# Three score buffers, eight probability buffers, one value bank and one shared bench in a causal-attention layer

**Profile.** How to read it: one execution, slowest core, us unless ns; L and a number is a source line. 1 busy time by engine, 2 the same in 40 slices (tenths; PEclk the granted TensorE clock), 3 DMA queues, 4 the chain that set the end, 5 groups by cost and what they waited for, 6 DMA issues and landing times.

```text
span 386.0 us, 10380 instructions
## 1 busy us (share of the span) xinstructions
PE 344.9 (89%) x4309; PEld 177.5 (46%) x4309; DVE 221.3 (57%) x780; ACT 286.0 (74%) x329; POOL 68.4 (18%) x115
## 2 busy tenths in 40 slices
PE   4856779798999699999999989999999999999883
PEld 3532434344454454464445534554454445345453
DVE  3797394796439777738763677334413442532463
ACT  1057598899979189959996899789888977996400
POOL 6213132113111202111201220102102201010210
PEclk9996889999999989999999999999999999999998
DMA  6100000000000000000000000000000000000000
GB/s 213 47 2 0 3 2 4 2 2 3 2 2 3 15 3 2 4 0 17 3 3 2 15 3 2 2 16 3 2 3 17 2 2 0 16 2 2 16 0 15
DMA packets 4262, 4.30 MB, mean 11 GB/s; under 512 B 784, under 2 KB 3216, under 8 KB 4208
## 3 DMA queue, kind: packets, MB, share of 16 engines
q1 hardware_dynamic: 4208, 3.55, 3.0%
HBM read 2.50 MB, written 1.05 MB: 9 GB/s over the span
## 4 chain that ended last, share of the span: by engine, by line
PE 66%; ACT 12%; issue 10%; DVE 7%; POOL 3%; DMA 1%; SPq 1%; POOLq 0%; ACTq 0%; DVEq 0%
PE mixed L647 28%; PE scores L631 18%; ACT probs L369 10%; PE bench L487 4%; PE bench L496 4%; PE bench L431 3%; PE bench L401 3%; POOL probs L722 2%; PE bench L489 2%; DMA xs<-x 1%; PE bench L470 1%; PE bench L407 1%; PE bench L460 1%; ACT parts L346 1%; PE bench L394 1%
## 5 line engine op out<-in xcount | busy, mean ns | idle before, releaser
L369 ACT ACTIVATE probs<-scores 128x1024 f32<-128x1024 f32 (+1 forms) x288 | 263.4, 978 | 53.9 <-PE scores L631 51.2
L647 PE MATMUL mixed<-probs,va 128*18 128x256 f32 (+1 forms) x2304 | 148.2, 376 | 3.7 <-POOL probs L722 3.6
L631 PE MATMUL scores<-qa,ka 64*128 64x256 bf16 (+1 forms) x1152 | 100.3, 271 | 18.8 <-ACT probs L369 10.9
L647 PEld LDWEIGHTS mixed<-probs,va 128*18 128x18 f32 x2304 | 54.4, 98 | 61.1 <-issue 29.8
L631 PEld LDWEIGHTS scores<-qa,ka 64*128 64x128 bf16 x1152 | 36.7, 94 | 85.9 <-ACT probs L369 55.0
L722 POOL TENSOR_SCALAR_AFFINE_SELECT probs<-probs 128x512 f32<-128x512 f32 x64 | 42.0, 674 | 183.2 <-ACT probs L369 182.9
L1088 DVE TENSOR_SCALAR hid<-bench,wib_s 128x256 f32<-128x256 f32 x28 | 12.3, 479 | 36.4 <-PE bench L489 36.4
L680 POOL TENSOR_TENSOR rs<-ve,half 128x2 f32<-128x2 f32 x21 | 14.9, 712 | 100.3 <-DVE ve L1032 100.1
L505 PE MATMUL mixed<-rm_rows,ident_b 128*128 128x256 bf16 x92 | 15.2, 314 | 5.7 <-POOL future L697 2.4
L431 PE MATMUL bench<-ident_b,parts 128*128 128x128 bf16 x224 | 18.5, 229 | 0.7 <-DVE qa L881 0.5
L487 PE MATMUL bench<-hT,wi_s 128*128 128x256 f32 x56 | 18.1, 405 | 0.0
(11 more groups left out here) (169 smaller groups left out, 330.6 us busy)
## 6 DMA issues: line engine op xcount, KB each, us to landing
xs<-x SPq DMA_DIRECT2D x4, 256.0 KB, 5.1
y<-out_s SPq DMA_DIRECT2D x7, 128.0 KB, 1.8
bias_s<-bias SPq DMA_DIRECT2D x1, 340.0 KB, 4.1
wi_s<-wi SPq DMA_DIRECT2D x1, 256.0 KB, 4.7
wff_s<-wo_ff SPq DMA_DIRECT2D x1, 256.0 KB, 4.0
wqkv_s<-wqkv SPq DMA_DIRECT2D x1, 192.0 KB, 2.8
oa<-lora_b SPq DMA_DIRECT2D x3, 64.0 KB, 4.2
y<-out_s SPq DMA_DIRECT2D x2, 64.0 KB, 1.6
```

The lines of the kernel that those rows point to most:

```text
L369: act.activation(probs[n % NB][:, :, 0:used], scores[n % RING][:, :, 0:used], ACT.Exp, scale=SCALE)\
L631: mm = pe.matmul(scores[n % RING][:, bank, col:col + w], ka[lo:lo + HR, pair, kt * P:(kt + 1) * P], qa[lo:lo + HR, pair, q:q + w], start=T ...
L647: mm = pe.matmul(mixed[r.bank][32 * hd:32 * hd + GV, r.q_from[j]:r.q_from[j] + w], va[:, kt, r.g, hd, :], probs[n % NB][:, bank, col:col + w],
```

**Starting point.**

| | before |
|---|---|
| median of 3 runs (lowest to highest) | 388.9 us (387.2 to 391.99) |
| profiled execution: its own time, its span | 387.83 us, 386.0 us |
| mean granted TensorE clock, share of full speed | 0.975 |
| PE busy | 344.9 us (89%) |
| ACT busy | 286.0 us (74%) |
| DVE busy | 221.3 us (57%) |
| POOL busy | 68.4 us (18%) |
| chain that ended last | PE 66%, ACT 12%, issue 10%, DVE 7%, POOL 3% |
| ACT exponential (L369), 288 of them | 263.4 us, mean 978 ns |
| PE values (L647), 2304 matmuls | 148.2 us |
| PE scores (L631), 1152 matmuls | 100.3 us |
| PE turnings (L431); projections (L401) | 18.5 us; 10.8 us |
| PE hidden layer (L487, L489); output (L496) | 18.1 us, 10.7 us; 15.7 us |
| DVE copy of a half-piece (L1166), 16 of them | 6.7 us, mean 420 ns |

**Reference program.**

```python
x = x + layernorm(attention(layernorm(x)))      # q, k, v = h @ W.T + b; rope(q), rope(k)
                                                # softmax(mask(q k^T / sqrt(8))) v, then @ Wo.T + bo
x = x + layernorm(ffn(layernorm(x)))
# ffn(h): e = argmax(h @ gate_W.T + gate_b)
#         relu(h @ wi.T + wi_b + (h @ lora_A[e].T) @ lora_B[e].T) @ wo.T + wo_b
```

**Modification.**

`RING` (score sets) goes from 2 to 3 and takes six PSUM banks; `NB` (buffers of probabilities) from 6 to 8. Both halves of a piece's values now share one bank, so a half begins only when the half before it has been copied out. One bench is left for projection, turning and epilogue; each stage waits until the stage that last used it has been read. (The second piece's projection alone uses the last score bank, before scores need it.) The orders of all four engines are new; only their beginnings are shown, PE's up to the first B and some letters on.

```diff
-RING = 2
-NB = 6
+RING = 3
+NB = 8
...
-SPLIT = 3
...
     "PE":
-        "01001WW1WWWWTTTTWWWBSSSSVSSVSTSTVTVTBSSFSFSVSSFVSSVSSVSTSTVSTSTSVFSBSSVSVSFSSVSVSSVFSVSESVSSVSTS"
+        "00011FFWWTWWW1TTTFBSSWWWSTSWTSSTSVVTSBSSSFVSFVSSSTVVFSSSTSVVSTSVSTSSVFBFSSVSSTVSTVTVSSSESVESSVSS"
...
     "DVE":
-        "NN010N01G01GF1NGGGGTGBGGGGVGTVTBFFGGFFGGGVGTTFBVFGGGGGGFEVLTEFETEBEVEEEFEEEVFGGGGGGFETFETVETETBF"
+        "N010N0GG10FGGF1GGGGTFGG1FBTGGGTBFVGFGFVNGFGTVFGGTBFGGFGVTLEEGTGEVBEGFFEEEEVEGGEGEGENEEVFFFGTGTT"
...
     "ACT":
-        "GGGTTTXXGGXXXGXXTXTXXXXXXGGXXXGXXTXXTXXXXXXXXXXGGXXGXXXXXXTXXXXTXXXXXXXXXXXXXXXXXXXXXXXXXXXXXXGX"
+        "GGGTTTGGGXXTXXXXXTGGXXXXXGXTXXXXXXXTXXGGXXXGXTXXXTXXXXXXXXXXXXXXXXXXGXXXXXXXXXXXXXXXXXXXXXXXXXXX"
...
-        mixed = [ctx.enter_context(nc.psum_tensor(f"mixed{c}", [P, BANK], F32)) for c in range(2)]
-        bench = [ctx.enter_context(nc.psum_tensor(f"bench{c}", [P, BANK], F32)) for c in range(2)]
+        mixed_all = ctx.enter_context(nc.psum_tensor("mixed", [P, BANK], F32))
+        mixed = [mixed_all[:, 2 * P * c:2 * P * (c + 1)] for c in range(2)]
         score_banks = [s[:, b, :] for s in scores for b in range(2)]
+        bench = [ctx.enter_context(nc.psum_tensor("bench", [P, BANK], F32)), score_banks[5]]
+        hidden_banks = [bench[0], score_banks[4], score_banks[5], mixed_all]
...
+        emptied = {}
+        def take(b):
+            if b in emptied:
+                nc.tensor.wait_ge(*emptied[b])
+            return bench[b]
+        def take_again(b, own):
+            return bench[b] if emptied[b] == own else take(b)
...
         def f_pe(i):
-            if i == 2:
-                pe.wait_ge(fd[0].sem, fd[0].at(0, "v"))
-            if i > 1:
-                wait_rows(pe, i - 1, 3)
+            m = take(b)
+            emptied[b] = (fd_.sem, fd_.at(turn, "xnT"))
...
         def t_pe(i):
-                if 0 < i < SPLIT and k >= 2:
-                    wait_rows(pe, i, k - 2)
-                elif i >= SPLIT and k:
-                    wait_rows(pe, i, k - 1)
...
+                if i:
+                    take(0)
+                    emptied[0] = (out_act if by_scalar(i, k) else out_dve, rows_by(by_scalar(i, k), i, k))
...
         def e_pe(j):
+            def turn(*, after, out):
+                own = (ed.sem, ed.at(j, after))
+                pe.wait_ge(*own)
+                m = take_again(0, own)
+                emptied[0] = (ed.sem, ed.at(j, out))
+                return m
...
-            pe.wait_ge(ed.sem, ed.at(j, "y"))
+            m = turn(after="y", out="yT")
...
         def all_scores():
                     if n >= RING:
                         pe.wait_ge(probs_ready, n - RING + 1)
+                    if n == 2:
+                        pe.wait_ge(fd[1].sem, fd[1].at(0, "v"))
...
         def all_values():
-                    if r.begins and r.p:
-                        pe.wait_ge(mixed_out, 2 * (r.p - 1) + r.bank + 1)
+                    if r.opens:
+                        pe.wait_ge(fd[r.p % 2].sem, fd[r.p % 2].at(r.p // 2, "v"))
+                    if r.begins and r.n:
+                        pe.wait_ge(mixed_out, 2 * r.p + r.bank)
```

More of the change, by code:

```diff
@@ new lines @@
+        "TSSVESSVSFSVSSVSVSSBESSSEVVVSSSEVESSSVVSSSEVSSSEEVVSSSEVVSSSFVFSSVFSSSTVSSTVSTVTVSSSEBSSSEVVSSTS"
+        "SVTSSVVSSSTVEVESSSTVSSVESSESSSVVSSSEVSSSEESVVESSSVVSSSEVESSVVSSSBFVSSSVVESSSEVSSVVESSSEVSSSESVEE"
+        "SSSFVSSVESSVSSVESSVSSEVSSFVSSTVVSSSTVSFVSSSFVSSFVVSSTVSSSTVESSBESSSVVVSSSTVTSSSVVTSSSVVESSSESSVV"
+        "SSSESSVVSSEESSSVVSSESSVESVESSVTSSSVVSSVVSSSEVESSSVVVESSSEVSSSESSVVSSSEEBSSSEVVSSSEVESSVVSSSVVSSV"
+        "SSEVSSEVSSSVVESSSESSVVSSSESSVEESSSVVSSSEVSSEVESSVVSSSVVSSVSSEVESSSVSSVVESSSESSVSESSSVEESSSVVVVV",
@@ L115 @@
     "DVE":
-        "NN010N01G01GF1NGGGGTGBGGGGVGTVTBFFGGFFGGGVGTTFBVFGGGGGGFEVLTEFETEBEVEEEFEEEVFGGGGGGFETFETVETETBF"
-        "EFGGGGFETFETEEGTGVTEFEEEEEEFGBGGGVFEFEETGTGTETEEEEFVEEEEEFGEGGEGEFBEEVEGTGTETEEEEEEETVEEEEEEEEEB"
-        "EEVEEEEEEEEEEEEEVEEEEEEEEEEEEEV",
+        "N010N0GG10FGGF1GGGGTFGG1FBGTGGGTBFVGFGFVNGFGTVFGGTBFGGFGVTLEEGTGEVBEGFFEEEEVEGGEGEGENEEVFFFGTGTT"
+        "TBGEGEVTETEFTEEETEEGGEVEEEEEBEFEVEEEEEEEFGEEGGEGEFVTFETFGFGFETGTBEGGGEVTETTEEGEGEEEEEVTEEEEEEEEB"
+        "EEEEVEEEEEEEEEEEEEVEEEEEEEEEEEV",
@@ L119 @@
     "ACT":
-        "GGGTTTXXGGXXXGXXTXTXXXXXXGGXXXGXXTXXTXXXXXXXXXXGGXXGXXXXXXTXXXXTXXXXXXXXXXXXXXXXXXXXXXXXXXXXXXGX"
-        "XXXXXXXXXXXXXXXXXXXXXXXGXXXXXXXXXXXXXXXXXXXXXXXXXXXXXXXXXXXGXXXXXXXXXXXXXXXXXXXXXXXXXXXXXXXXXXXX"
-        "XXXGXXXXXXXXXXXXXXXXXXXXXXXXXXXXXXXXXXXXXXXXXXXXXXXXXXXXXXXXXXXXXXXXXXXXXXXXXXXXXXXXXXXXXXXXXXXX"
+        "GGGTTTGGGXXTXXXXXTGGXXXXXGXTXXXXXXXTXXGGXXXGXTXXXTXXXXXXXXXXXXXXXXXXXXXXXGXXXXXXXXXXXXXXXXXXXXXX"
+        "XGXXXXXXXXXXXXXXXXXXXXXXXXXXXXXXXXXXXXXXXXXXXXXXXXXXXXXXXXXXXXXXXXXXXXXXXXXXXGXXXXXXXXXXXXXXXXXX"
@@ L123 @@
+        "XXXXXXGXXXXXXXXXXXXXXXXXXXXXXXXXXXXXXXXXXXXXXXXXXXXXXXXXXXXXXXXXXXXXXXXXXXXXXXXXXXXXXXXXXXXXXXXX"
         "XXXXXXXXXXXXXXXXXXXXXXXXX",
     "POOL":
-        "NNNMMMMMMMMMMMMMMMMMMMMMMEMMEMMMMMMMMEEMMEMMMMEMMEMMEMMEMMEEMMMMEMMEEMMMMEEEMMMMEEEMMEMM",
+        "NMMMMMMMMMMNMMMMMMMMMMEMMEMMMMMEMMMMMNEEMMMMEMMEMEMMMEMMEEMMMMMMEMMEEMMMEMEEMMEMMEEMMEMM",
 }
@@ L254, in turned_at @@
         def turned_at(i, k):
-            return (score_banks[k] if i == 0 else bench[1 - k % 2 if i < SPLIT else 0][:, :]).bitcast(BF16)
+            return (score_banks[k] if i == 0 else bench[0][:, :]).bitcast(BF16)
         def turned_to(i, k):
@@ L378, in _ @@
             for f in (2, 3):
-                act.activation(hid[:, f, :], mixed[f - 2][:, 0:2 * P], ACT.Relu,
+                act.activation(hid[:, f, :], hidden_banks[f][:, 0:2 * P], ACT.Relu,
                                bias=wib_s[:, f:f + 1]).then_inc(ta.sem, 1)
+        emptied = {}
[5 more added lines that the diff above has]
+            return bench[b] if emptied[b] == own else take(b)
         def f_pe(i):
             pe, fd_, fp_, turn = nc.tensor, fd[i % 2], fp[i % 2], i // 2
-            m, xn, xnT = bench[1 if i == 1 else 0], xn_[:, i % 2, :, :], xnT_[:, i % 2, :]
-            if i == 2:
-                pe.wait_ge(fd[0].sem, fd[0].at(0, "v"))
-            if i > 1:
-                wait_rows(pe, i - 1, 3)
+            b, xn, xnT = 1 if i == 1 else 0, xn_[:, i % 2, :, :], xnT_[:, i % 2, :]
+            m = take(b)
+            emptied[b] = (fd_.sem, fd_.at(turn, "xnT"))
             pe.wait_ge(fd_.sem, fd_.at(turn, "xb"))
@@ L399, in f_pe @@
             pe.wait_ge(fd_.sem, fd_.at(turn, "xnT"))
+            m = take_again(b, (fd_.sem, fd_.at(turn, "xnT")))
+            emptied[b] = (fd_.sem, fd_.at(turn, "qkb"))
             for t in range(2):
@@ L405, in f_pe @@
             pe.wait_ge(fd_.sem, fd_.at(turn, "qkb"))
+            m = take_again(b, (fd_.sem, fd_.at(turn, "qkb")))
+            emptied[b] = (fd_.sem, fd_.at(turn, "v"))
             for t in range(2):
@@ L436, in e_pe @@
         def e_pe(j):
-            pe, m = nc.tensor, bench[1]
-            cols = 2 * j * P
+            pe, cols = nc.tensor, 2 * j * P
+            def turn(*, after, out):
[4 more added lines that the diff above has]
+                return m
             if j == 0:
                 pe.wait_ge(w2_in, 8 * 16)
-                wait_rows(pe, SPLIT - 1, 2)
-            else:
-                pe.wait_ge(ed.sem, ed.at(j - 1, "fb"))
+            m = take(0)
+            emptied[0] = (ed.sem, ed.at(j, "y"))
             pe.wait_ge(mixed_out, 2 * (j + 1))
@@ L457, in e_pe @@
             yield
-            pe.wait_ge(ed.sem, ed.at(j, "yT"))
+            m = turn(after="yT", out="ab")
             for t in range(2):
@@ L462, in e_pe @@
             yield
-            pe.wait_ge(ed.sem, ed.at(j, "hb"))
+            m = turn(after="hb", out="hT")
             for t in range(2):
@@ L467, in e_pe @@
             yield
-            pe.wait_ge(ed.sem, ed.at(j, "hT"))
+            m = turn(after="hT", out="lg")
             for t in range(2):
@@ L472, in e_pe @@
             yield
-            pe.wait_ge(ed.sem, ed.at(j, "u3"))
+            m = turn(after="u3", out="umT")
             for k in range(2):
@@ L479, in e_pe @@
             yield
-            pe.wait_ge(ed.sem, ed.at(j, "umT"))
             if j == 0:
@@ L483, in e_pe @@
             for f in range(FC):
+                if f % 2 == 0:
+                    m = turn(after=("umT", "h1")[f // 2], out=("h1", "h3")[f // 2])
                 hidden, half_bank = slice(f * P, (f + 1) * P), m[:, 2 * P * (f % 2):2 * P * (f % 2 + 1)]
-                if f == 2:
-                    pe.wait_ge(ed.sem, ed.at(j, "h1"))
                 pe.matmul(half_bank, wi_s[:, hidden], hT[:, :], start=True, stop=False)
@@ L492, in e_pe @@
                     yield
-            pe.wait_ge(ed.sem, ed.at(j, "h3"))
+            m = turn(after="h3", out="fb")
             for t in range(2):
@@ L515, in tail_pe @@
         def tail_pe():
-            pe, j, (s0, s1, s2, s3) = nc.tensor, NP - 1, score_banks
```

(23 more changed lines are left out.)

**Outcome.** The edit saved 8.0% of the run time.

The change made the kernel faster: 359.09 us (356.8 to 360.16, four runs) against 390.24 us (387.2 to 391.99, four runs), a ratio of 0.920 with a 95% interval of 0.912 to 0.928. The range of the prediction, 364 to 388 us, does not hold it. The profiled execution took 359.6 us, its span is 357.8 us.

A forecast was written before the change was run, and what follows sets the result against it. PE and ACT were taken to share the limit, with PE's own work as a floor of 294 us. 388.9 - 18 (waits regained) + 3 (sharing) + 1 (head) gave about 375 us, range 364 to 388.

The forecast's parts named there:

- the mechanism of depth: Score buffers: a third one lets PE bank one more exponential, 1.0 us, ahead of an epilogue, projection or turning stage.
- the 14 us forecast: Whole kernel: the predicted gain, from 388.9 us to about 375 us.
- PE and ACT take turns in holding each other up: Steady stretches: ACT waits 51.2 us for scores, PE's weight loads 55.0 us for exponentials; PE is busy 97%, ACT 84%.
- PE needs 1.53 us per round: PE's rounds: eight score matmuls at 0.54 us plus sixteen of values at 0.99 us, against ACT's 1.95 us.
- a floor of 294 us: Run of exponentials: 144 PE rounds, 220 us, plus 74 us for five large groups of other stages.
- at most 37 us can go: Run of exponentials: upper bound on the gain, 294 us against some 331 us, smaller groups left out.
- 18 us are taken as regained: Run of exponentials: the gain credited to the third score buffer, 18 us of the at most 37 us.
- 8.0 us is one long wait outside the steady run: ACT's waits for scores: 8.0 us of the 51.2 us set aside, leaving 43 us.
- Sharing one bench and one bank of values costs 3 us: Projection, turning, epilogue and half-pieces: waits for copies of 0.4 to 0.7 us, mostly filled by other work; 3 us.
- The head costs 1 us: Kernel start: ACT takes three stages of the second piece before its first exponential, priced at 1 us.
- The strongest way to the other side: Bench hand-overs: DVE falls behind, PE stands; 70 epilogue stages at 0.4 us cost 28 us, about 399 us; slower 0.08.

**Why the prediction was wrong.**

The direction was right, and so was the mechanism of depth, that a third set of score buffers takes up waits; the gain was 31.2 us by the medians where 14 were forecast.

Step by step:

- *PE and ACT take turns in holding each other up, and a third score buffer loosens that.* Right. ACT's wait for scores fell from 51.2 to 25.3 us, PE's own waits for exponentials before score matmuls from 10.9 to 1.4 us, and those of value matmuls for POOL's masks from 3.6 to 0.3 us. With the third buffer left unused the changed kernel took 424.65 us. What it brings here without longer groups is close to the 14 us forecast: with PE's groups of equal matmuls taken apart the changed kernel took 372.9 us, 14.7 us less than the kernel before beside it. That is partly luck, since some of the 14.7 us come from the gap of 8.0 us below, which the forecast had set aside.
- *PE needs 1.53 us per round, 0.54 for eight score matmuls and 0.99 for sixteen of values, so its own work sets a floor of 294 us for the run of exponentials; at most 37 us can go, and 18 us are taken as regained.* This is the step that failed. The run shrank by 30.3 us, to 300.6 us; the floor and the 37 us were not crossed, but the 18 us, which no working backs, were too small, and the 1.53 us behind the floor is no constant of the work. A round's price depends on what stands next to what: a group of matmuls of one kind costs 0.10 to 0.13 us beside its members. The third buffer allowed an order with 117 fewer changes between kinds, and nothing in the sum priced that, though the diff shows three sets and two rounds of values standing together, and the rows read from the trace had 0.39 us for one set and 0.54 for two. With PE's groups taken apart again, and the rest of the change left alone, the kernel took 372.9 us, 13.8 us more, for 102 more changes of kind; with 61 more it took 367.4. By these medians a change costs 0.135 us, and 117 are 16 us; by PE's busy time in a stretch at the full clock it costs 0.12 us, and 117 are 14 us.
- *Of ACT's 51.2 us of waiting, 8.0 us is one long wait outside the steady run, which leaves 43 us.* This was misread. The wait ended at 135.2 us, in the middle of the run from 30 to 361 us: PE's order had no scores between the turnings of a piece. The new order has them, and the longest wait fell to 2.2 us. Five exponentials around it took 12.7 us before and 6.4 us after, and also only 6.6 and 6.2 us in the two kernels with two sets, so these 6 us are the work of the new order and not of the third set.
- *Sharing one bench and one bank of values costs 3 us.* Not measured by itself. In the trace after, value matmuls waited 0.2 us in all for the copy of a half-piece. PE's waits before bench stages add up to about 12 us, against about 5.5 before; part of both lies in the head. With two sets and the groups apart the kernel stayed 20.0 us above the kernel before, so the sharing may cost more than 3 us where sets are few; this stays open.
- *The head costs 1 us.* Roughly right: the first exponential starts 1.8 us later.
- *The strongest way to the other side, hand-overs of the bench that make PE stand 28 us more.* It did not come: PE stands 30.3 us in all, and stood 41.1 before.

The main cause of the measured outcome is thus the third score set together with an order of PE that uses it. About half of the 31.2 us is PE doing the same matmuls in less time, because it changes kind less often: 13.8 us came back when its groups were taken apart, and 14 to 16 us is the price of 117 changes. Most of the rest is standing: PE stood 41.1 us before and 30.3 us after, and some 6 us of the shorter run, part of them standing, is the one long gap that the new order filled. The halves cannot be had one by one: with two sets, long groups made the kernel slower than short ones (424.7 against 407.5 us), and groups of five sets on three buffers lost 11.6 us. Eight buffers of probabilities alone, on the kernel before, changed nothing (387.9 against 387.6 us).

The Trainium skill, page "TensorEngine Tiling (Array Packing)", section Key Properties, says that changing the tiling mode, and not just the tile, drains TensorE. The trace agrees in kind: scores use tiles of 64 rows, values tiles of 18 columns and the epilogue 128 or 96 rows and all 128 columns, and each group of scores or values costs 0.10 to 0.13 us more than its members.

New operands alone do not carry this price in the trace. In the hidden layer of the epilogue two kinds of matmul alternate in pairs, with other weights, other inputs and another type (f32 of 128 rows, bf16 of 96 rows). The bf16 pair takes 0.22 us between f32 pairs, 0.11 us a matmul, and the second f32 pair takes 0.43 us right after it, where the first took 0.63 us right after scores (from start to start 0.43 and 0.54 us). That speaks for the mode. No run changed the mode alone, so that it is the reason is not shown.

Open as well is what the kernel gains from the third set over the best order for two. The old orders on the new banks were not tried: with one bench two chains would, by their letters, wait for each other in them.

**What to carry to other kernels.**

Where PE sets the pace and serves several small kinds of matmul in turn, price a group and its members apart, from groups of two lengths in the trace; a buffer then pays twice, once by taking up waits and once by letting equal steps stand together. Group up to what the buffers hold and no further, and count the changes of kind in a diff that reorders a static schedule before forecasting from the old price of a round. Take a "floor" from the old trace only for what the change leaves in its place. And before a long wait is set aside as a special case, look where in time it lies and whether the new order still has it.

**What was not expected of the hardware.**

Group length changed PE's cost for the same matmuls: one, two and three sets of four score matmuls took 0.33, 0.54 and 0.77 us, sixteen and thirty-two value matmuls 0.99 and 1.85 us. Pairs of unlike matmuls of 128 and 96 rows, both of 128 columns, alternated at no such price: 0.22 and 0.43 us, against 0.63 us for the pair right after scores. At the full clock a further change of kind came to 0.12 us of PE's busy time, alike for 39 and for 71 changes. And a busy share hid it: from the 121st exponential to the last PE was busy 97% of the time before and 99% after, at the same full clock and with nearly the same matmuls, and needed 167.4 us in place of 181.8.
